# Values cleared and copied at units 10 to 15, the selection matrix built earlier, routing one unit later, transfers reordered

## The diff under test

- GpSimd clears the value tile `V` at units 10 to 13, two pieces each, instead of at unit 0; the values of block 0 are computed and copied at units 14 and 15 instead of 6 and 7, and ScalarE copies a sequence in one go instead of in two halves.
- The selection matrix `SEL` is built at unit 4, and so ahead of the combine parts of unit 6 instead of behind them.
- VectorE's routing pieces come one unit later each (the last two together at unit 6).
- SyncE's queue: the parts of block 0 go before those of the initial keys; the even masks are filled by sequence instead of by half of the heads, and the second fill is issued behind the stacks of sequence 0; the initial keys lie in DRAM in front of block 0's keys, and one DMA reads both for sequence 0; for sequence 1 VectorE copies them from sequence 0, at unit 12.
- ScalarE issues the expert weights of chunks 2 and 3 at units 1 and 2.

```diff
...
-    V_AT = {6: (0, 0), 7: (0, 1), 21: (1, 0), 22: (1, 1)}
+    CLEAR_AT = {10: (0, 2), 11: (2, 4), 12: (4, 6), 13: (6, 8)}
+    V_AT = {14: (0, 0), 15: (0, 1), 21: (1, 0), 22: (1, 1)}
     ROWS_AT = {10: [("c", 0)], 18: [("m", 0)], 31: [("m", 1)]}
     MAX_FROM = {10: 0, 23: 1}
     MAX_STEPS = ((2, 2, 2, 2, 2, 2, 1), (2, 2, 2, 2, 2, 2, 1))
...
             return nc.dram_tensor(name, shape, dt, kind="Internal").ap()
         q_dram = [dram(f"q{b}_dram", [P, NR, TB], bf16) for b in range(NBLK)]
-        k_dram = [dram(f"k{b}_dram", [P, NR, TB], bf16) for b in range(NBLK)]
-        ki_dram = dram("ki_dram", [P, NR, WIN], bf16)
+        ki_dram = dram("k0_dram", [P, NR, WIN + TB], bf16)
+        k_dram = [ki_dram[:, :, WIN:WIN + TB], dram("k1_dram", [P, NR, TB], bf16)]
         ident = sb("ident", [P, P])
...
         s_qfill = sem("query_stack_filled")
         s_rowq = sem("query_row_steps")
         s_kmask = [sem(f"odd_key_masks{s}_stored") for s in range(SEQ)]
-        s_kmd = sem("even_key_masks_stored")
+        s_kmd = [sem(f"even_key_masks{s}_stored") for s in range(SEQ)]
         s_kiz = sem("key_init_cleared")
         s_qkh = sem("qk_weights_high")
         s_qkl = sem("qk_weights_low")
...
-        s_kis = [sem(f"key_init_stacked{s}") for s in range(SEQ)]
+        s_kis = sem("key_init_copied")
...
             def stacked(t):
                 return t.rearrange("(h d) r t -> (d r) h t", d=DH)
-            def fill_even_masks(h0, h1):
+            def fill_even_masks(s):
                 for rows in (slice(1, ODD_END, 2), slice(ODD_END, P)):
                     n = len(range(rows.start, rows.stop, rows.step or 1))
-                    sp.dma_start(KS[rows, 0, h0:h1, :, :].rearrange("p h s r -> p (h s) r"),
+                    sp.dma_start(KS[rows, 0, :, s, :],
                                  maskb[rows, :].rearrange("p (a r) -> p a r", a=1)
-                                 .broadcast_to([n, (h1 - h0) * SEQ, L])).then_inc(s_kmd, 16)
-
-            def load_key_init(s):
-
-                sp.dma_start(KS[STACK, 0, :, s, 0:WIN], stacked(ki_dram)).then_inc(s_kis[s], 16)
+                                 .broadcast_to([n, H, L])).then_inc(s_kmd[s], 16)
             def load_stacks(b, s):
...
                     sp.wait_ge(sem, 16 * (NSTK[b] - 2))
                 sp.dma_start(KS[STACK, 1, :, s, :], keys[:, :, own]).then_inc(sem, 16)
-                sp.dma_start(KS[STACK, 0, :, s, WIN:L], keys[:, :, s * L:(s + 1) * L - WIN]).then_inc(sem, 16)
+                if b == 0 and s == 0:
+
+                    sp.wait_ge(s_kid, 16 * len(sum(K_ROWS, ())))
+                    sp.dma_start(KS[STACK, 0, :, 0, :], stacked(ki_dram)[:, :, 0:L]).then_inc(sem, 16)
+                else:
+                    sp.dma_start(KS[STACK, 0, :, s, WIN:L], keys[:, :, s * L:(s + 1) * L - WIN]).then_inc(sem, 16)
             def max_rows(b):
...
             sp.dma_start(bias[:, :], gate_bias.rearrange("(a e) -> a e", a=1).broadcast_to([P, E])).then_inc(s_bias, 16)
             sp.wait_ge(s_mask, 6)
-            fill_even_masks(0, H // 2)
+            fill_even_masks(0)
             load_weights(1)
             store_parts(0, 0)
+            store_parts(0, 1, 2)
+
             sp.wait_ge(s_ki, 4)
             for a in range(NPART):
-                store_rows(ki_dram, kip, a, K_ROWS[a], s_kid)
-            store_parts(0, 1, 2)
-
-            fill_even_masks(H // 2, H)
-            sp.wait_ge(s_kid, 16 * len(sum(K_ROWS, ())))
-            for s in range(SEQ):
-                load_key_init(s)
+                store_rows(ki_dram[:, :, 0:WIN], kip, a, K_ROWS[a], s_kid)
             sp.wait_ge(s_qfill, 2)
             sp.wait_ge(s_pst[0], 16 * NPST)
             for s in range(SEQ):
                 sp.wait_ge(s_kmask[s], KEY_FILLS[s])
                 load_stacks(0, s)
+                if s == 0:
+                    fill_even_masks(1)
             store_parts(1, *range(NPART))
             sp.wait_ge(*filled("x", NBLK - 1))
...
                 pool.wait_ge(s_rm, 2)
                 pool.tensor_scalar(flat(MS), flat(MS), 0.0, None, ALU.add).then_inc(s_rm, 1)
-            def selection():
+            def one_hots():
                 diagonal = [ident[0:3 * E, a * E:(a + 1) * E] for a in range(3)]
                 pool.tensor_tensor(one_hot[:, :], diagonal[0], diagonal[1], ALU.add).then_inc(s_sel, 1)
                 pool.wait_ge(s_sel, 1)
                 pool.tensor_tensor(one_hot[:, :], one_hot[:, :], diagonal[2], ALU.add).then_inc(s_sel, 1)
+
+            def selection():
+
                 pool.wait_ge(s_sel, 2)
                 pool.tensor_copy(SEL[:, :].rearrange("p (e y) -> p e y", y=I),
                                  one_hot[:, :].rearrange("p (e y) -> p e y", y=1)
...
                 if n in HIGH_AT:
                     weights_low(HIGH_AT[n])
                 if n == 0:
-                    clear_values(0, 3)
+                    one_hots()
                     route_group_mask()
-                    clear_values(3, SEQ * NQ)
-                    values_ones()
+                if n == COMBINE_AT - 2:
+                    selection()
                 if n == COMBINE_AT:
                     route_parts()
-                    selection()
+                if n in CLEAR_AT:
+                    clear_values(*CLEAR_AT[n])
+                if n - 1 in CLEAR_AT and n not in CLEAR_AT:
+                    values_ones()
                 for w in weighted_at[n]:
                     low(w)
                 if n == PARTS_AT + 1:
...
                     if th % (NT * H // SEQ) == 0:
                         pe.wait_ge(s_stk[b][s], 16 * NSTK[b])
-                        pe.wait_ge(s_kis[s], 16)
-                        pe.wait_ge(s_kmd, 64)
+                        if b == 0:
+                            pe.wait_ge(s_kmd[s], 2 * 16)
+                        if b == 0 and s > 0:
+                            pe.wait_ge(s_kis, 1)
                     for part_ in range(P // QB):
                         half, later = divmod(part_, WIN // QB)
...
                     act.wait_ge(s_dn, units_to(c - D_SLOTS))
                 for loaded, hi, _ in w_parts(c):
                     nc.scalar.activation(hi, loaded, copy).then_inc(s_wh, 1)
-                if c >= 2 and c + 1 < NCH:
+                if c > 2 and c + 1 < NCH:
                     load_weights(c + 1)
             def front_high(b):
...
                 act.wait_ge(*filled("r", 0))
                 nc.scalar.activation(flat(SC), before_bank["r", 0][:, 0:NTA * E], ACT.Sigmoid).then_inc(s_br, 1)
-            def values(b, s, half):
-
-                if b == 0 and half == 0:
+            def values(b, s):
+
+                if b == 0:
                     act.wait_ge(s_vz, SEQ * NQ)
                     act.wait_ge(s_viz, 1)
                     act.wait_ge(s_vinit, 16)
...
                 act.wait_ge(*ready("v", b, s))
                 src = front("v", b, s)
                 earlier, later, whole = slice(0, WIN), slice(WIN, P), slice(0, P)
-                halves = (((0, later, 0, earlier), (1, whole, 0, whole)),
-                          ((2, earlier, 0, later), (2, later, 1, earlier), (3, whole, 1, whole)))
-                for w, rows, c, tokens in halves[half]:
+                for w, rows, c, tokens in ((0, later, 0, earlier), (1, whole, 0, whole), (2, earlier, 0, later),
+                                           (2, later, 1, earlier), (3, whole, 1, whole)):
                     diag = (V[rows, s * NQ + w, :].rearrange("p (i x) -> p i x", x=V_STEP)[:, :, 0:P]
                             .rearrange("p i (g y) -> p i g y", y=HG * DH)[:, :, :, 0:DH])
                     last = nc.scalar.activation(diag, src[tokens, c * P:(c + 1) * P]
                                                 .rearrange("p (g i d) -> p i g d", g=NG, i=HG), copy)
-                if half == 1:
-                    last.then_inc(used("v", b, s)[0], 1)
+                last.then_inc(used("v", b, s)[0], 1)
             def max_rows(b):
...
                     if use[0] == "m":
                         max_rows(use[1])
                 silu(n)
-                if n == 0:
-                    load_weights(2)
+                if n in (1, 2):
+                    load_weights(n + 1)
                 if n == PARTS_AT:
                     front_part1(1, 0)
                     front_part1(1, 1)
                 elif n == PARTS_AT + 1:
                     front_part2(1, 0)
                     front_part2(1, 1)
-                if n - 1 in V_AT and V_AT[n - 1][0] == 0:
-                    values(*V_AT[n - 1], 1)
                 for use in beside[n]:
                     if use[0] == "v":
-                        values(use[1], use[2], 0)
-                        if use[1] > 0:
-                            values(use[1], use[2], 1)
+                        values(use[1], use[2])
                     elif use[0] == "c":
                         combine_rows(use[1])
                 for h in highs:
...
```

(17 more changed lines are left out.)

## What the kernel has to compute

```python
xn = _layernorm(x)
# attention: 16 heads of 8, each query sees 64 keys; 63 initial keys and values go before the sequence
k_pad = concatenate([last_k_init, xn @ Wk.T]); v_pad = concatenate([last_v_init, xn @ Wv.T])
attn = softmax(q . k_win * dh ** -0.5); out = (attn . v_win) @ Wo.T
# experts: 32 of 64 inner rows, 8 of them taken for each token, and a shared one
sc = sigmoid(xn @ gate_w.T) + gate_bias        # top 4 of 8 groups, then top 8 experts
combine = sum(one_hot(top8) * weights)         # tokens x experts
routed = einsum(silu(xn @ w_gate) * (xn @ w_up) * combine, w_down)
x = x + attention + routed + shared
```

## Baseline

| | before |
|---|---|
| median of 3 runs (lowest to highest) | 143.58 us (143.06 to 145.2) |
| the profiled execution, its own time | 142.68 us |
| its span on the slowest core (all cores) | 139.6 us (138.7 to 139.7) |
| busy: PE, DVE, ACT, POOL | 91%, 66%, 65%, 63% of the span |
| longest wait of PE after the start | 2.8 us, `pF` L780 (first maxima) <- issue |
| bytes moved by DMA | 14.76 MB |

### One profiled run, no edit

How to read it: one execution, slowest core, us unless ns; L and a number is a source line. 1 busy time by engine, 2 the same in 40 slices (tenths; PEclk the granted TensorE clock), 3 DMA queues, 4 the chain that set the end, 5 groups by cost and what they waited for, 6 DMA issues and landing times.

```text
span 139.6 us, 4341 instructions; the slowest of 8 cores (138.7 to 139.7 us)
## 1 busy us (share of the span) xinstructions
PE 127.5 (91%) x1744; PEld 95.7 (69%) x1744; DVE 92.4 (66%) x214; ACT 90.4 (65%) x168; POOL 88.2 (63%) x115
## 2 busy tenths in 40 slices
PE   5979979996497999999899999999999998999990
PEld 5968847684365777676677778777677675777770
DVE  4896987977299787556455635766887556527351
ACT  7978944679546433756876889734244449887840
POOL 7868599989954855877464672713738533666630
PEclk9999999999999999999999999999999999999999
DMA  3996785998999950300003199431000000000003
GB/s 112 221 229 186 185 231 173 229 187 186 207 227 294 217 198 5 113 14 0 5 2 104 21 201 211 133 93 29 32 5 0 0 14 5 0 5 5 0 0 150
DMA packets 20848, 14.76 MB, mean 106 GB/s; under 512 B 6751, under 2 KB 18910, under 8 KB 20830
## 3 DMA queue, kind: packets, MB, share of 16 engines
q1 hardware_dynamic: 19822, 11.95, 35.2%
q10 hardware_dynamic: 1008, 2.56, 6.8%
HBM read 9.27 MB, written 3.77 MB: 93 GB/s over the span
## 4 chain that ended last, share of the span: by engine, by line
PE 76%; POOL 10%; issue 6%; DVE 3%; ACT 3%; POOLq 0%; ACTq 0%; DVEq 0%
PE pR L710 11%; PE pR L712 9%; PE pR L711 9%; PE pO L710 7%; PE pR L897 7%; PE pC L817 6%; PE pF L780 5%; PE pO L711 5%; PE pO L712 5%; PE pF L874 5%; DVE X L1210 2%; POOL maskb L637 2%; POOL pairs L555 2%; PE pC L750 1%; PE pF L760 1%
## 5 line engine op out<-in xcount | busy, mean ns | idle before, releaser
L609 POOL TENSOR_TENSOR HL<-HID,HH 128x512 fp32r<-128x512 f32 x34 | 43.9, 1291 | 36.7 <-ACT HH L1098 36.7
L1090 ACT ACTIVATE SG<-pR 128x512 f32<-128x512 f32 x34 | 20.3, 597 | 34.8 <-PE pR L712 34.6
L1290 DVE TENSOR_TENSOR HID<-pR,SG 128x512 f32<-128x512 f32 x34 | 23.4, 689 | 11.1 <-PE pR L712 7.8
L710 PE MATMUL pR<-xh,gu_hi 128*128 128x512 f32 x68 | 29.2, 430 | 1.1 <-DVE HID L1290 1.0
L1300 DVE TENSOR_TENSOR HID<-HID,pC 128x512 f32<-128x512 f32 x32 | 21.9, 683 | 9.9 <-PE pC L817 9.9
L712 PE MATMUL pR<-xh,gu_lo 128*128 128x512 f32 x68 | 26.8, 394 | 0.0
L711 PE MATMUL pR<-xl,gu_hi 128*128 128x512 f32 x68 | 26.7, 393 | 0.0
L1098 ACT ACTIVATE HH<-HID 128x512 fp32r<-128x512 f32 x34 | 21.4, 629 | 0.0
L1106 ACT ACTIVATE PT<-pF 128x512 f32<-128x512 f32 x32 | 17.5, 597 | 5.1 <-PE pF L874 5.0
L1279 DVE TENSOR_REDUCE NM<-pF 128x5 f32<-128x480 f32 (+1 forms) x26 | 15.8, 644 | 7.5 <-PE pF L780 7.5
L710 PE MATMUL pO<-HH,d_hi 128*128 128x512 f32 x34 | 18.1, 532 | 0.0
(11 more groups left out here) (131 smaller groups left out, 189.3 us busy)
## 6 DMA issues: line engine op xcount, KB each, us to landing
w_raw<-w_experts ACTq DMA_DIRECT2D x6, 384.0 KB, 5.7
QS<-q_dram SPq DMA_DIRECT2D x4, 384.0 KB, 7.6
KS<-k_dram SPq DMA_DIRECT2D x4, 384.0 KB, 8.0
KS<-k_dram SPq DMA_DIRECT2D x4, 288.0 KB, 8.5
k_dram<-KP SPq DMA_DIRECT2D x4, 256.0 KB, 5.6
w_raw<-w_experts SPq DMA_DIRECT2D x2, 384.0 KB, 5.8
KS<-maskb SPq DMA_DIRECT2D x2, 384.0 KB, 4.5
q_dram<-QP SPq DMA_DIRECT2D x2, 384.0 KB, 5.6
```

The costliest lines, as they stand in the source:

```text
L609: pool.tensor_tensor(HL[:, n % HH_SLOTS, :], HID[:, n % HID_SLOTS, :], HH[:, n % HH_SLOTS, :].bitcast(f32), ALU.subtract).then_inc(s_hl, 1)
L710: nc.tensor.matmul(dst, hi, m_hi, start=start, stop=False)
L1090: nc.scalar.activation(silu_at(n), gate_bank(n)[:, :], ACT.Silu).then_inc(s_sg, 1)
L1290: v.tensor_tensor(HID[:, n % HID_SLOTS, :], up_bank(n)[:, :], silu_at(n), ALU.mult).then_inc(s_h1, 1)
```

## Measured

Change in run time: +3.9%.

The changed kernel took 148.18 us (median of 4 runs, 146.87 to 148.9) against 143.5 us before (median of 4). The two medians are 3.3% apart. Some executions of any kernel fall in a second, slower state of the chip, so the ratios from here on, with 95% intervals, compare runs in the faster state alone, and here that is 1.0387 (1.0322 to 1.0453). The change makes the kernel slower by 3.9%.

A forecast was written before the change was run, and what follows sets the result against it. PE was taken to bound the kernel once the experts' down products have begun, so its waits between units 8 and 16 count in full; -3.8 -1.8 +1.5 +3 +1.7 = +0.6 us, forecast 143.9 us, likely 140.8 to 146.6.

The forecast's parts named there:

- a net gain of 4.1 us by unit 13: Units 10 to 13: 3.8 us from earlier stacks and 1.8 us of clock saved, less 1.5 us of new wait at unit 13.
- The stacks of sequence 0 land earlier: Unit 10: the stacks come about 3.5 us earlier, near 33 us, saving up to 3.8 us.
- the combine rows ready by then: Unit 10: the combine rows are ready when the stacks land, near 33 us, with no wait counted for them.
- The gain of 3.8 us, and 1.8 us more from the fall of the clock: Unit 10: an earlier start saves up to 3.8 us, perhaps with 1.8 us of lower clock; both enter the sum in full.
- 1 to 2 us at unit 13: Unit 13: sequence 1's stacks come hardly earlier, so PE, now ahead, waits 1 to 2 us; the sum takes 1.5.
- The fall of the clock costs 1.8 us: Behind the idle at unit 10 the clock halves, a matmul takes 0.63 us instead of 0.39, losing some 1.8 us.
- TensorE stands at units 14 and 15 until the values are copied: Units 14 and 15: the second maxima fill waits for the values' bank, nearer 3 us first, then 1.7 us.
- a lower clock behind the new stalls: Behind the 3 us stall at unit 14: it may pull the clock down again; no size given.
- The forecast's own sum: Whole kernel: -3.8 -1.8 +1.5 +3 +1.7 = +0.6 us, beside a forecast of 143.9 us.

## Looking back

### Why the prediction was wrong

The main cause: the values of block 0 were computed between fills of maxima, in a ring of two PSUM banks, in a stretch in which TensorE is the bound. The second fill of maxima in units 14 and 15 needs the bank that holds the values, and ScalarE frees it only after SiLU and six copies. TensorE stood 3.1 to 3.6 us for that in the two units, and behind the first of the two stalls the clock fell to half on three of the eight cores (0, 3 and 4). With the values put behind the maxima within the same units, and nothing else altered, the ratio to the kernel before fell from 1.0387 to 1.0051; with the values back at units 6 and 7 it was 0.999; with the values part alone on the old kernel it was 1.0585.

The forecast was 143.9 us within 140.8 to 146.6; it came to 148.18. It had these stalls, with 4.7 us for the two. What failed is what it set against them, a net gain of 4.1 us by unit 13. Point by point:

- **The stacks of sequence 0 land earlier, so the first maxima start up to 3.8 us earlier, with the combine rows ready by then: right in kind, too large, and the rows were not ready.** The first maxima start 2.1 to 3.2 us earlier on the eight cores. Seven of them then wait 0.9 to 1.0 us, and core 7 0.4 us, for ScalarE's copy of the combine rows ahead of the second fill; this wait had been put at nothing.
- **The gain of 3.8 us, and 1.8 us more from the fall of the clock, counts in full but for 1 to 2 us at unit 13: this step failed.** It made 4.1 us of net gain at the first maxima of sequence 1. Measured were 0.8 to 1.3 us on five cores, and on cores 1, 4 and 7 a loss of 0.1 to 1.5 us. On core 0 the start gives 2.3 us and the full clock 1.8; the wait for the combine rows takes 1.1 and unit 13 takes 1.8, which leaves 1.2. On core 7 the start gives 3.2 us and the clock nothing, as it had not fallen there; the combine rows take 0.6 and unit 13 takes 4.1, which makes a loss of 1.5. Nor was it mainly the stacks of sequence 1 that TensorE stood for at unit 13: on five cores it was VectorE's new copy of the initial keys (1.6 us), which had no term in the sum, and on cores 1, 6 and 7 the stacks (2.1 to 3.9 us).
- **The fall of the clock costs 1.8 us: about right where it fell, but worth little to the span.** Before the change, the way from the first maxima to the fill of unit 13 took 8.2 to 8.7 us on the five cores where the clock fell and 6.7 us on cores 1, 4 and 7, where it did not (on core 2, from which the price had been read, the difference is 1.5 us). Yet the spans are nearly the same. Cores 4 and 6 both start the maxima at 36.03 us; core 4 is 1.5 us ahead at unit 13, stops there for 0.77 us in the middle of the fill, and ends 0.5 us ahead. Cores 1 and 7 stop in the same place for 0.8 us. What they stop for is not shown; it is not the stacks, for which TensorE waits 25 matmuls earlier. The mistake was to read this price from the slowest core alone. The cores before the change:

```profile
core 1: 138.9 us, clock 1.000
...
core 4: 138.7 us, clock 0.997
...
core 6: 139.2 us, clock 0.988
core 7: 139.6 us, clock 1.000
```

- **TensorE stands at units 14 and 15 until the values are copied: right.** The sizes given were 3 and 1.7 us; measured were 1.5 to 2.0 and 1.5. On core 0 the clears were late by only 0.36 us. With the values part alone on the old kernel, where TensorE does not wait at unit 13, they were late by 1.88 us on core 2 and the first stall was 3.53 us. The reading is that TensorE's wait at unit 13 lets GpSimd catch up.
- **Left out of the sum.** The value matmuls now take 1.1 us where TensorE is the bound (0.54 us from their start to the next fill, twice); at units 6 and 7 TensorE still had a wait of 1.9 to 3.3 us ahead of it, at unit 10, in which that time could go. And a lower clock behind the new stalls was mentioned but given no term. On core 0, after the change, unit 14's second fill and unit 15's first are 4.73 us apart, on core 2, at full clock, 3.17 us. That is 1.6 us. On core 7, the slowest, a whole stretch of 6 us ran at half the clock; there it had fallen not behind a bank stall but in the wait of 3.9 us for the stacks at unit 13:

```profile
44.00:50.00 6.00, 4.73 (x42) 3.73 (x43) 2.51 (x4) 0.00 (x0) 2.82 (x4) 0.50 1.00 259
```

The half level is 1.2 GHz of 2.4: in such stretches matmuls of 512 columns start 0.43 us apart, otherwise 0.23. The Trainium skill, "TensorE: Matmul & The Clock Gate", section "Wait — 56ns, not 53.3ns?", states 426.7 and 215.7 ns for the same two; by that, the trace agrees at the lower level and is some 0.015 us longer at the upper.

- **Sum.** At unit 13 the eight cores stand between 1.3 us ahead and 1.5 us behind. From there to unit 16 they take 13.1 to 15.3 us, against 8.7 to 9.8 before: 3.1 to 3.6 us of stalls, 1.1 us of moved matmuls, and up to 2.2 us of clock, less the stop of 0.8 us on the three cores that had one. From unit 16 on the difference is 0.7 us at most. Together the spans are 3.5 to 7.1 us longer by core (142.7 to 146.7 us against 138.7 to 139.7), and the metric takes the worst of eight. (The forecast's own sum, +0.6 us on the 143.58 us before, gives 144.2 us and not 143.9.)

Why the two banks must be waited for at all is plain from the program: a fill waits until its bank's last reader has signalled. The Trainium skill, "PSUM — Partial Sum Buffer", section "PSUM bank collisions raise a hardware error", states the rule that PSUM is guarded by a semaphore for each bank and quadrant, or more simply for each bank. The program does it by bank; no run here took that wait away.

### What to carry to other kernels

In a ring of buffers with several users the order of the fills decides who waits: a user that is slow to release (here ScalarE's 2 us of SiLU and copies) belongs where the next fill of that buffer is a unit away, not half a microsecond. Before crediting an earlier start, look for the next wait on the same path, on every core: a gain ends at the second transfer, or at a copy that the change itself has put there, if that does not come earlier too. A price read at one core (a fall of the clock) should be held against the cores without it: if they do not end sooner by as much, something else stands behind it. And a stop in the profile is not put down to the nearest transfer before the place of the wait in the program has been compared with the matmul at which the engine stopped.

### What was not expected of the hardware

- The clock did not follow the length of the idle time. Before the change core 7 stood 3.3 us at unit 10 and stayed at full clock (1.00 from 36 to 43 us); core 5 stood 1.9 us and fell, to a mean of 0.76 over that stretch. After, cores 4 and 5 had the same waits up to unit 14 (1.0, 1.6 and 2.0 us); behind the last of these core 4 fell to half (0.50 from 49 to 52 us) and core 5 did not.
- The same DMA, in the same place in the queue, landed at different times on different cores of one execution: after the change it held back the first maxima of sequence 1 until 43.5 us on core 6 and 45.3 us on core 7, which had both got to them at 41.1 us, while on core 5 it had landed by 43.0 us. In a kernel whose metric is the slowest core, a transfer that lands just in time on most cores is late on one.
- Before the change TensorE stopped for 0.77 to 0.82 us behind the 33rd of the 40 matmuls of unit 13 on the three cores that had kept the full clock at unit 10, and on none of the five others. No wait of the program stands there, and the profile names nothing that ended the stop. The cause is open.
